# Four graph convolutions: products in another order, and the mean, skip and layer norm of each chunk moved into the loop

## The chip, the cores and the metric

The kernel runs on one core of a Trainium2 chip. The time is the device time of one execution in microseconds (us). The core has five engines that run side by side and meet through semaphores: TensorE (PE in the profile; PEld is its weight load), VectorE (DVE), ScalarE (ACT), GpSimd (POOL) and SyncE (SP), which here only issues transfers. Matrix products land in PSUM, a memory of eight banks of 512 floats per partition, that DVE and ACT read and POOL can't.

## What is computed

Four graph networks one after another on 3125 nodes with 64 features and 100000 edges. The change is about the second, four transformer convolutions:

```python
def transformer_conv(h, src, dst, Wq, bq, Wk, bk, Wv, bv, Ws, bs):
    q = h @ Wq + bq;  k = h @ Wk + bk;  v = h @ Wv + bv
    logits = sum(q[dst] * k[src], axis=-1) / sqrt(64)
    e = exp(logits - segment_max(logits, dst)[dst])
    a = e / segment_sum(e, dst)[dst]
    return segment_sum(a[:, None] * v[src], dst) + h @ Ws + bs

h = relu(layernorm(transformer_conv(x, ...), ln0_g, ln0_b))
for i in range(3):
    hi = transformer_conv(h, ...)
    h = relu(layernorm(hi + h, ln_g[i], ln_b[i]))
x = layernorm(x + h)          # plain layer norm, no gain
```

## The kernel before

The graph is handled as a dense matrix. For every pair of a target node (row) and a source node (column) a table `logs` in main memory holds the logarithm of the number of edges between them (a very negative number where there is none). A convolution then is dense attention, scores + `logs`, with 25 chunks of 128 target rows against all 3125 source columns. `conv_phase` (L1104) runs once for each of the four convolutions, l = 0 to 3, and each engine has its own program in it. A phase ends with a barrier of all engines (L104).

**Preparation.** PE turns h (25 transposes, L1152), DVE copies all of it to `hT` (L1233), PE makes the queries of all nodes (L1161), ACT copies them to `qT` (L1308), then the keys (L1161, L1310), then values and skip product together (L1165), which DVE copies to `v` and `res` (L1236, L1237). Each of these uses seven banks, so each waits for the copy before it. The weights come by 14 transfers that SP issues at the start of the phase (L1137 to L1140); SP's loads of `logs` follow (L932). The scores of chunks 0 and 1 come ahead of the loop.

**Loop.** In the turn for chunk c, PE transposes the exponentials of c in seven groups (L993), multiplies them with the values (`apply`, L1011), and in between makes the scores of c+2 (L1178, L1181, `look`). DVE copies three of the seven groups out of PSUM (L1081, `vector_odd`), ACT four (L1031). DVE adds `logs` to the scores and finds the row maximum (L1067, `vector_peak`, then `vector_neg`, L1073 and L1076); ACT takes the exponential (L1037). At the end DVE copies the weighted sums of c to `sums` (L1085), and PE's first `apply` of c+1 waits for that copy. In convolutions 1 to 3 three chunks make one turn of a hardware loop. In convolution 0 the 25 chunks are written out one by one, and `logs` is made on the way: POOL gathers two rows of running counts per target (L960, L964), DVE subtracts them (L974, `counts`), ACT takes the logarithm (L980), DVE tidies it (L986), SP stores it (L927).

**Tail.** When all 25 chunks are done PE folds the two halves of every sum together (25 products, `fold_sums`, L1019), and DVE works on all 25 chunks at once, [128, 1600] per instruction: division by the sum of exponentials (L1101), skip (L1287, L1289), layer norm (L727 to L735, with a square root on ACT, L741), gain and offset (L1297, L1298), clamp (L1299). Convolution 3 adds x and does a second layer norm.

Of the kernel before, what the change touches and what calls it, by code (L numbers as in the profile page):

```python
# [15 lines left out]
F32 = mybir.dt.float32  # L16
# [727 lines left out]
def node_phase(nc, io, dram, keep):  # L744


    with phase(nc, "nd") as ph:
# [17 lines left out]
        loaded, got, joined, turned, copied, mm, acted, dv, rows_in = (ph.sem(n) for n in (  # L765
            "loaded", "got", "joined", "turned", "copied", "mm", "acted", "dv", "rows_in"))
# [4 lines left out]
        def _(sp):  # L771
# [10 lines left out]
            sp.dma_start(b5[:, :], column(io["L0_gnn_b5"])).then_inc(loaded, 16)  # L782

# [88 lines left out]
class Softmax:  # L872


    def __init__(self, nc, ph, dram, l, ring, buffers, unroll, ahead, counts=False, by_scalar=(0, 2, 4, 6), by_vector=(1, 3, 5)):
# [9 lines left out]
        self.sums = ph.sb("sums", [P, NP])  # L885
        self.fold = ph.sb("fold", [P, F])
        self.parts, self.den = ph.sb("parts", [P, 2 * NC]), ph.sb("den", [P, NC])
# [65 lines left out]
    def pool_counts(self, pool, upto, before):  # L953
# [13 lines left out]
        for c in range(NC):  # L967
            gather(c)

# [133 lines left out]

def conv_phase(nc, io, dram, keep, l):  # L1104

    with phase(nc, f"c{l}") as ph:

        kT, qT = ph.sb("kT", [P, NP]), ph.sb("qT", [P, NP])
        wq, wk, wvs = ph.sb("wq", [P, 2 * F]), ph.sb("wk", [P, 2 * F]), ph.sb("wvs", [P, 2 * F])
        q_st = [ph.sb(f"q_st{u}", [P, P]) for u in range(3)]  # L1110
        res = ph.sb("res", [P, NC, F])
        gain, offset = ph.sb("gain", [P, F]), ph.sb("offset", [P, F])
        sm = Softmax(nc, ph, dram, l, ring=3, buffers=3, unroll=3, ahead=2, counts=(l == 0))
        mid, square, agg = (t[:, 0:NC * F].rearrange("p (c f) -> p c f", f=F) for t in sm.xs)
        w = norm_scratch(ph, mid, square)
# [3 lines left out]
        (blank, loaded, turned, copied, mm, acted, staged, scored, dv) = (ph.sem(n) for n in (  # L1119
            "blank", "loaded", "turned", "copied", "mm", "acted", "staged", "scored", "dv"))  # L1120
        block = ph.block()
        if l == 0:
            W = {k: io[f"L1_gnn_W{k}0"] for k in "qkvs"}
            B = {k: io[f"L1_gnn_b{k}0"] for k in "qkvs"}
            g_d, b_d = io["L1_gnn_ln0_g"], io["L1_gnn_ln0_b"]
        else:
            W = {k: io[f"L1_gnn_W{k}"][l - 1] for k in "qkvs"}
            B = {k: io[f"L1_gnn_b{k}"][l - 1, :] for k in "qkvs"}
            g_d, b_d = io["L1_gnn_ln_g"][l - 1, :], io["L1_gnn_ln_b"][l - 1, :]
        h = keep["x"] if l == 0 else keep["h"]  # L1130

        @block.sync
        def _(sp):
            sp.wait_ge(blank, 1)
            for to, pair in ((wq, "qq"), (wk, "kk"), (wvs, "vs")):
                for lo, of in zip((0, F), pair):
                    sp.dma_start(to[0:F, lo:lo + F], W[of]).then_inc(loaded, 16)  # L1137
                    sp.dma_start(to[F:AUG, lo:lo + F], row(B[of])).then_inc(loaded, 16)
            sp.dma_start(gain[:, :], row(g_d).to_broadcast([P, F])).then_inc(loaded, 16)
            sp.dma_start(offset[:, :], row(b_d).to_broadcast([P, F])).then_inc(loaded, 16)  # L1140
            sm.load(sp)

        @block.gpsimd
        def _(pool):

            if l == 0:
                sm.pool_counts(pool, keep["upto"], keep["upto_before"])

        @block.tensor
        def _(pe):  # L1150
            for c in range(NC):
                ins = pe.transpose(flat[0:F, P * c:P * c + P], h[:, c, :], keep["ident"][:, :])  # L1152
            ins.then_inc(turned, 1)
            pe.wait_ge(loaded, 16 * 14)
            pe.wait_ge(copied, 1)
            for n, weight in enumerate((wq, wk)):
                if n:
                    pe.wait_ge(acted, n)
                for k in range(0, NP, SW):
                    m = min(SW, NP - k)  # L1160
                    ins = pe.matmul(flat[:, k:k + m], weight[:, :], hT[:, k:k + m], start=True, stop=True)  # L1161
                ins.then_inc(mm, 1)
            pe.wait_ge(acted, 2)
            for c in range(NC):
                ins = pe.matmul(flat[:, P * c:P * c + P], hT[:, P * c:P * c + P], wvs[:, :], start=True, stop=True)  # L1165
            ins.then_inc(mm, 1)
            pe.wait_ge(copied, 2)
# [17 lines left out]
            for c in range(2):  # L1185
                for b in range(NS):
                    scores(c, c, b, fresh=(c == 0 and b < 2))

            def body(c, i):
# [14 lines left out]
                look(0)  # L1204
                look(1)
# [9 lines left out]
                look(3)  # L1215
                apply(4)
# [3 lines left out]
            sm.loop(pe, body)  # L1220
            sm.fold_sums(pe)

        @block.vector
        def _(dve):
            for t in (wq, wk, wvs):
                ins = dve.memset(t[F:P, :], 0.0)
            ins.then_inc(blank, 1)
            dve.memset(hT[F:P, :], 1.0)
# [950 lines left out]
```

## Time and profile before

| | us |
|---|---|
| median of 3 runs | 4413.01 (4412.38 to 4413.60) |
| the profiled execution, its own time | 4417.68 |
| its span, first to last instruction | 4415.9 |
| the four convolutions, first to last instruction | 1384.9 to 2861 of the span |
| PE, DVE, ACT, POOL busy over the span | 2842.1, 2988.6, 1238.1, 1820.7 |

The profile is one execution. An engine's busy time is that of its instructions; a matmul's end is modelled, and a float32 product is two records. The granted clock is the share of TensorE's full clock that it was given: 1.00 is 2.4 GHz, 0.50 is 1.2 GHz. Where a row ends with `[a <-b]`, the engine had been idle for a us, and b released it.

### The profile page before, as it was taken

Reading aid. Unit: us, or ns where it says so; the run is one execution under the profiler, and the core shown is the slowest. Engines: PE = TensorE matmul, PEld = TensorE weight load, DVE = VectorE, ACT = ScalarE, POOL = GpSimd, SP = SyncE. Lnnn points to the kernel's source line nnn. Section 1 sums busy time; section 2 is a strip of 40 time slices with the busy share of each in tenths; the row PEclk is TensorE's granted clock in tenths of the full one; section 3 lists DMA queues with packets and bytes.
Section 4 is the critical chain, followed back from the end, with each engine's and each line's share of the span. In section 5 each row is a group of like instructions: output and inputs, shape, how many; then the busy total and the mean of one; then the engine's idle time right before and its main releaser. Section 6 shows DMA issues by size and latency. Waiting matters only on the chain. (4 is left out here: it accounts for less than half of the span.)

```text
span 4415.9 us, 59376 instructions
## 1 busy us (share of the span) xinstructions
PE 2842.1 (64%) x19382; PEld 2072.4 (47%) x19382; DVE 2988.6 (68%) x4550; ACT 1238.1 (28%) x1942; POOL 1820.7 (41%) x1799
## 2 busy tenths in 40 slices
PE   1055555555525577689789789634766767774497
PEld 1033333333313344456556556423656656663365
DVE  9477777777532788746646556627778778784796
ACT  0011111111111577445345345300111111111284
POOL 4577777777740122000000000047777777771000
PEclk9977777777756798899899899855877877877698
DMA  5066666666621688344144134124566556561252
GB/s 186 22 152 169 165 169 176 172 172 166 152 47 76 251 325 316 146 158 159 51 155 159 68 140 160 42 51 90 106 118 119 108 115 123 108 123 36 84 201 88
DMA packets 736961, 598.41 MB, mean 136 GB/s; under 512 B 485479, under 2 KB 675748, under 8 KB 713324
## 3 DMA queue, kind: packets, MB, share of 16 engines
q1 hardware_dynamic: 462650, 389.91, 31.2%
q0 software_dynamic: 62880, 140.49, 11.4%
q10 hardware_dynamic: 211282, 66.03, 6.2%
q8 instruction: 92, 1.51, 0.1%
q14 instruction: 57, 0.47, 0.0%
HBM read 395.62 MB, written 200.61 MB: 135 GB/s over the span
## 5 line engine op out<-in xcount | busy, mean ns | idle before, releaser
L498 POOL DMA_INDIRECT ms_got_s<-table_src,ms_st_src x782 | 798.1, 1021 | 246.3 <-issue 235.8
L1588 POOL DMA_INDIRECT sh_got_s<-sheaf_src,sh_st_src x782 | 772.5, 988 | 243.3 <-issue 237.7
L1067 DVE CUSTOM_DVE_ANT_0 c_xs<-c_pa,c_logs 128x1024 f32<-128x1024 f32 (+1 forms) x400 | 379.2, 968 | 196.3 <-PE c_pa L1178 116.6
L126 POOL DMA_INDIRECT spread<-dst_tab,first_idx x25 | 24.3, 970 | 1131.6 <-DVEq L100 1124.3
L1011 PE MATMUL c_pa<-c_esT,c_v 128*64 128x128 f32 (+1 forms) x5000 | 400.9, 287 | 85.9 <-DVE c_esT L1081 59.4
L1770 PE MATMUL sh_pin<-ident,sh_term 128*128 128x128 f32 x3200 | 416.5, 298 | 24.9 <-DVEq L1686 24.9
L1770 PEld LDWEIGHTS sh_pin<-ident,sh_term 128*128 128x128 f32 x3200 | 414.1, 215 | 26.4 <-DVEq L1686 26.4
L1011 PEld LDWEIGHTS c_pa<-c_esT,c_v 128*64 128x64 f32 (+1 forms) x5000 | 278.7, 139 | 224.5 <-issue 119.8
L1178 PE MATMUL c_pa<-c_kT,c_q_st 64*128 64x512 f32 (+1 forms) x800 | 344.4, 552 | 43.1 <-DVE c_peaks L1067 27.6
L993 PE MATMUL c_pa<-ident,c_xs 128*128 128x128 f32 x2500 | 370.7, 287 | 0.0
L1037 ACT ACTIVATE c_xs<-c_xs,c_neg 128x1536 f32<-128x1536 f32 x200 | 317.7, 1589 | 57.9 <-DVE c_neg L1076 57.7
L628 PE MATMUL ms_pc<-ms_hot_l,ms_hot_x 128*125 128x256 bf16 (+1 forms) x1408 | 204.2, 305 | 198.6 <-DVE ms_hot_l L532 198.3
L1181 PE MATMUL c_pa<-c_kT,c_q_st 64*128 64x512 f32 x600 | 327.1, 655 | 0.0
L628 PEld LDWEIGHTS ms_pc<-ms_hot_l,ms_hot_x 128*125 128x125 bf16 x1408 | 168.3, 176 | 326.1 <-issue 326.0
L549 DVE TENSOR_TENSOR ms_sums<-ms_pc,ms_sums 125x256 f32<-125x256 f32 x704 | 297.6, 423 | 27.7 <-DVE ms_run_max L573 9.6
L993 PEld LDWEIGHTS c_pa<-ident,c_xs 128*128 128x128 f32 x2500 | 276.6, 143 | 71.3 <-issue 71.1
L1031 ACT ACTIVATE c_esT<-c_pa 128x512 f32<-128x512 f32 (+1 forms) x400 | 203.9, 513 | 374.2 <-PE c_pa L993 373.5
L1081 DVE COPY c_esT<-c_pa 128x512 f32<-128x512 f32 x300 | 206.7, 689 | 135.8 <-PE c_pa L993 135.4
L1786 PE MATMUL sh_pout<-ident,sh_run 128*128 128x128 f32 x400 | 86.9, 357 | 235.0 <-ACT sh_out_t L1849 235.0
L1681 DVE TENSOR_TENSOR sh_term<-sh_got_s,sh_pin 128x2048 f32<-128x2048 f32 x104 | 230.9, 2281 | 0.9
L1178 PEld LDWEIGHTS c_pa<-c_kT,c_q_st 64*128 64x128 f32 x800 | 139.5, 195 | 185.2 <-issue 135.1
L1701 DVE TENSOR_TENSOR_SCAN sh_run<-sh_cont,sh_run,sh_pin 128x512 f32<-128x512 f32 x100 | 128.0, 1280 | 107.7 <-PE sh_pin L1770 104.0
(365 smaller groups left out, 5016.4 us busy)
## 6 DMA issues: line engine op xcount, KB each, us to landing
c_logs<-logs SPq DMA_DIRECT2D x75, 1562.5 KB, 6.5
prefix<-ms_sums SPq DMA_DIRECT2D x44, 1792.0 KB
logs<-c_logs SPq DMA_DIRECT2D x25, 1562.5 KB, 7.9
at_logs<-logs SPq DMA_DIRECT2D x25, 1562.5 KB
runs<-ms_out_t ACTq DMA_DIRECT2D x200, 128.0 KB
sh_cont<-cont SPq DMA_DIRECT2D x100, 256.0 KB
sums<-sh_out_t ACTq DMA_DIRECT2D x100, 256.0 KB
ms_seq<-in_dst_seq SPq DMA_DIRECT2D x200, 64.1 KB
```

Of the source, the lines that this page charges most:

```text
L498: pool.indirect_dma_start(got_s[u][:, i, q, :], None, dram["table_src"], bass.IndirectOffsetOnAxis(st_src[u][:, i, q:q + 1].bitcast(U32), ...
L549: dve.tensor_tensor(sums[u][:, at:at + 2, :], pc[j % 4][0:ND5 * HI, 2 * g:2 * g + 2, :], base.to_broadcast([ND5 * HI, 2, LOW]), ALU.add).t ...
L628: ins = pe.matmul(pc[j % 4][0:ND5 * HI, i:end, :], hot_x[k % 2][:, 4 * h + i, 0:ND5 * HI], hot_l[k % 2][:, 4 * h + i, :].rearrange("p (o n ...
L993: ins = pe.transpose(self.pa[0:m, 4 + g % 3, P * j:P * j + P], self.xs[i % self.ring][:, P * k:P * k + m], ident)
L1011: ins = pe.matmul(self.pa[lo:lo + F, 7, 0:P], self.v[0:m, k, :], self.esT[0:m, k, :], start=(k < 2), stop=(k >= NC - 2), tile_position=(0, ...
L1037: act.activation(part, part, ACT.Exp, bias=self.neg[i % self.unroll][:, 0:1], accum_out=self.parts[:, ds(c * 2 + h, 1)]).then_inc(self.exp ...
L1067: dve.tensor_tensor_reduce(xs[:, lo:lo + m], scores(b, lo, m), logs[:, lo:lo + m], 1.0, -3e38, ALU.add, ALU.max, self.peaks[:, b:b + 1]).t ...
L1178: ins = pe.matmul(pa[:, 2 * (b % 2), 0:min(m, SW)], q[0:F, :], kT[0:F, lo:lo + min(m, SW)], start=True, stop=True, tile_position=(0, 0))
L1181: ins = pe.matmul(pa[:, 2 * (b % 2) + 1, 0:m - SW], q[F:P, :], kT[F:P, lo + SW:lo + m], start=True, stop=True, tile_position=(F, 0))
L1588: pool.indirect_dma_start(got_s[r][:, 4 * i + k, :], None, dram["sheaf_src"], bass.IndirectOffsetOnAxis(st_src[u][:, i, k:k + 1].bitcast(U ...
L1681: s.mark(dve.tensor_tensor(terms[k][:, :, :].rearrange("p t (a h) -> p t a h", a=4), got_s[r][:, :, 2 * H16 + H16 * b:2 * H16 + H16 * (b + ...
L1770: ins = pe.matmul(pin[j % 2][:, P * (i % 4):P * (i % 4) + P], term[:, 4 * i + 2 * k:4 * i + 2 * k + 2, :].rearrange("p t f -> p (t f)"), k ...
```

## The change

It touches `conv_phase` alone, and what it needs of its helpers. `attention_phase`, which uses the same `Softmax`, keeps its old way.

1. *Order of the preparation.* The copies go bank by bank instead of over seven banks. PE transposes seven groups, each with a semaphore of its own; ACT and DVE copy them out in turns. The keys come first, with the first bank of queries ahead of them; odd banks of keys use the other half of the array's columns, so that they land in partitions 64 to 127. The other six banks of queries and the seven banks of values and skip stand between the scores of chunks 0 and 1 (`more_q`, `vs_product`). The values are copied by DVE (`values`), which adds the skip h there and then.
2. *Mean, skip and layer norm in the loop.* `finish` does this for one chunk: in turn c for chunk c-1, on DVE, behind `vector_neg` and ahead of the copy of the sums. PE folds chunk c-1 with one product (`fold`) behind the scores of the turn, into bank 3. Mean and variance come from `bn_stats` and `bn_aggr`; 1/sqrt(variance) comes from POOL, as a power (`root`). Convolution 3 has two of these per chunk. `look(1)` waits until `finish` has read bank 3 (`read_back`). The last chunk's `finish` stands behind the loop. The loop of convolutions 1 to 3 now peels chunk 0 off.
3. *Weights a layer ahead.* Two sets of tiles; the 12 transfers for convolution l+1 are issued by SP at the start of convolution l, ahead of the loads of `logs`, those of convolution 0 in the node phase.
4. *Constants.* The row of ones for the biases is written by POOL rather than DVE, ahead of POOL's gathers in convolution 0.

```diff
         @block.sync
         def _(sp):
-            sp.wait_ge(blank, 1)
-            for to, pair in ((wq, "qq"), (wk, "kk"), (wvs, "vs")):
-                ...
-            sp.dma_start(gain[:, :], row(g_d).to_broadcast([P, F])).then_inc(loaded, 16)
-            sp.dma_start(offset[:, :], row(b_d).to_broadcast([P, F])).then_inc(loaded, 16)
+            if l < 3:
+                load_conv_weights(sp, io, keep["conv"][(l + 1) % 2], l + 1, weighted)
             sm.load(sp)
+            if l < 3:
+                sp.wait_ge(weighted, 16 * CONV_LOADS)
 
         @block.gpsimd
         def _(pool):
+            pool.memset(hT[F:AUG, :], 1.0).then_inc(blank, 1)
+            ...
+            def root(n):
+                pool.wait_ge(spread_known, n)
+                pool.tensor_scalar(variance[:, :], moments[:, 1:2], LN_EPS, None, ALU.add).then_inc(guarded, 1)
+                pool.wait_ge(guarded, n)
+                pool.tensor_tensor(rstd[:, :], variance[:, :], power[:, :], ALU.pow).then_inc(rooted, 1)
 
             if l == 0:
-                sm.pool_counts(pool, keep["upto"], keep["upto_before"])
+                sm.pool_counts(pool, keep["upto"], keep["upto_before"], lambda c: root(c - 5) if c > 5 else None)
+                for n in range(NC - 5, NC + 1):
+                    root(n)
+            else:
+                ...
+                with pool.Fori(0, NC * NORMS):
+                    ...
+                    root(now)
 
         @block.tensor
         def _(pe):
...
+            pe.wait_ge(blank, 2)
+            flipped(0)
+            q_product(0)
+            for g in range(NG):
+                lo, m = BANKS[g]
+                half = F * (g % 2)
+                flipped(g)
+                pe.matmul(pa[half:half + F, g, 0:m], weights["k"][:, :], hT[0:AUG, lo:lo + m], start=True, stop=True,
+                          tile_position=(0, half)).then_inc(k_made, 1)
...
+            first(0)
+            pe.wait_ge(k_even, 2)
+            first(1)
+            more_q(1)
+            more_q(2)
+            first(2)
+            more_q(3)
+            first(3)
+            more_q(4)
+            scores(1, 1, 0)
+            more_q(5)
+            more_q(6)
+            scores(1, 1, 1)
+            vs_product(0)
+            vs_product(1)
+            scores(1, 1, 2)
+            vs_product(2)
+            vs_product(3)
+            scores(1, 1, 3)
+            for g in (4, 5, 6):
+                vs_product(g)
+            pe.wait_ge(vs_out, NG)
+            pe.sem_inc(read_back, 1)
+
+            def fold(c, i):
+                pe.wait_ge(read_back, c + 1)
+                if type(c) is int and c + 3 >= NC:
+                    pe.wait_ge(sm.peaked, NC * NS)
+                pe.matmul(pa[:, 3, 0:F], sm.sums[:, P * (i % 3):P * (i % 3) + P], sm.fold[:, :], start=True, stop=True).then_inc(sm.folded, 1)
...
                 look(0)
+                if i:
+                    pe.wait_ge(read_back, c)
                 look(1)
...
                 look(2)
                 look(3)
+                if i:
+                    fold(last, i - 1)
                 apply(4)
...
         @block.vector
         def _(dve):
...
+            def moments_of(s, x, n):
+                s.do(dve.bn_stats(stats[:, :], x))
+                dve.sem_inc(halved, 1)
+                dve.bn_aggr(moments[:, :], stats[:, :]).then_inc(spread_known, 1)
+                dve.wait_ge(spread_known, n)
...
+            def finish(c, i):
+                s = Steps(dve, dv, c * PER)
+                ...
+                dve.wait_ge(sm.ready, 1)
+                dve.wait_ge(sm.exped, c * 2 + 2)
+                s.do(dve.tensor_scalar(den[:, :], sm.parts[:, ds(c * 2, 1)], sm.parts[:, ds(c * 2 + 1, 1)], 1e-30, ALU.add, ALU.max))
+                s.do(dve.reciprocal(den[:, :], den[:, :]))
+                dve.wait_ge(sm.folded, c + 1)
+                s.do(dve.scalar_tensor_tensor(a, pa[:, 3, 0:F], den[:, 0:1], chunk(res), ALU.mult, ALU.add))
+                dve.sem_inc(read_back, 1)
+                moments_of(s, a, c * NORMS + 1)
+                s.do(dve.scalar_tensor_tensor(b, a, moments[:, 0:1], weights["gain"][:, :], ALU.subtract, ALU.mult))
+                dve.wait_ge(rooted, c * NORMS + 1)
+                s.do(dve.scalar_tensor_tensor(a, b, rstd[:, 0:1], weights["offset"][:, :], ALU.mult, ALU.add))
+                if l < 3:
+                    s.do(dve.tensor_scalar(chunk(keep["h"]), a, 0.0, None, ALU.max))
+                else:
+                    s.do(dve.scalar_tensor_tensor(b, a, 0.0, chunk(keep["x"]), ALU.max, ALU.add))
+                    moments_of(s, b, c * NORMS + 2)
+                    dve.wait_ge(rooted, c * NORMS + 2)
+                    s.do(dve.tensor_scalar(chunk(keep["x"]), b, moments[:, 0:1], rstd[:, 0:1], ALU.subtract, ALU.mult))
...
                 if sm.has(c + 2):
                     sm.vector_neg(dve, c + 2, i + 2)
                 logs(1)
-                sm.vector_out(dve, c, i)
+                if i:
+                    finish(last, i - 1)
+                sm.vector_sums(dve, c, i)
                 if l == 0 and sm.has(c + 4):
                     sm.vector_counts(dve, c + 4)
 
-            sm.loop(dve, body)
-            s = Steps(dve, dv)
-            sm.vector_mean(dve, s, agg)
-            ...
-            norm_vector(dve, s, w, 1, res[:, :, :], agg)
-            ...
+            loop(dve, body)
+            finish(NC - 1, NC - 1)
```

## Rows read from the trace of the kernel before

**Rows 1.** Preparations of convolutions 0, 1: window, length, busy PE PEld DVE ACT POOL, clock, DMA, GB/s.

```profile
1384.88:1489.60 104.72, 43.74 (x159) 24.89 (x159) 42.10 (x40) 26.52 (x22) 12.30 (x10) 0.65 0.48 189
...
1866.47:1922.79 56.32, 38.84 (x145) 23.12 (x147) 18.64 (x29) 11.46 (x12) 0.00 (x0) 0.77 0.31 116
```

**Rows 2.** Stages, the loops of convolutions 0 and 1.

```profile
1476.30:1840.60 364.30, 278.09 (x2198) 182.86 (x2197) 298.55 (x405) 253.40 (x307) 68.49 (x42) 0.90 0.77 296
...
1922.10:2168.60 246.50, 246.12 (x2214) 168.43 (x2212) 151.03 (x339) 132.64 (x219) 0.00 (x0) 1.00 0.38 138
```

**Rows 3.** Stages, the tails of convolutions 0 to 3.

```profile
1840.58:1866.47 25.89, 5.79 (x50) 5.69 (x51) 18.70 (x17) 0.23 (x1) 0.00 (x0) 0.64 0.00 1
...
2165.99:2196.45 30.46, 8.62 (x50) 8.43 (x51) 20.52 (x18) 0.23 (x1) 0.00 (x0) 0.54 0.00 0
2495.63:2523.29 27.66, 5.79 (x50) 5.68 (x51) 20.53 (x18) 0.23 (x1) 0.00 (x0) 0.64 0.00 0
...
2821.72:2861.39 39.67, 5.83 (x51) 5.72 (x52) 32.13 (x26) 0.51 (x3) 0.00 (x0) 0.61 0.00 0
```

**Rows 4.** Timeline from convolution 0 to 1: start, length, engine, line, operation, out<-in.

```profile
1864.30 0.99 DVE L1299 TENSOR_SCALAR h<-c_xs 128x1600 f32<-128x1600 f32 x1
...
1866.47 5.41 PE L1152 MATMUL c_pa<-ident,h 128*64 128x128 f32 x25 [20.04 <-PEq L104]
```

**Rows 5.** Timeline of convolution 1's preparation; the last is a transfer row, landing last.

```profile
1873.82 1.39 SPq L932 DMA_DIRECT2D c_logs<-logs  x3
...
1877.80 7.66 PE L1161 MATMUL c_pa<-c_esT,c_wq 128*128 128x512 f32 x14 [5.91 <-DMA c_offset<-in_L_gnn_ln_b]
...
c_logs<-logs SPq DMA_DIRECT2D x3, 1562.5 KB, 8.2
```

**Rows 6.** Timeline of DVE in convolution 0's preparation, and a transfer row, landing last.

```profile
1442.01 6.73 DVE L974 TENSOR_TENSOR c_logs<-c_logs,c_before 128x3125 f32<-128x3125 f32 x2
1455.73 3.42 DVE L974 TENSOR_TENSOR c_logs<-c_logs,c_before 128x3125 f32<-128x3125 f32 x1 [6.99 <-DMA c_before<-prefix,upto_before]
...
c_before<-prefix,upto_before POOLq DMA_INDIRECT x4, 10.2
```

**Rows 7.** Timeline of one chunk in convolution 1's loop.

```profile
2071.86 0.15 DVE L1076 TENSOR_SCALAR c_neg<-c_neg 128x1 f32<-128x1 f32 x1
2071.99 0.29 DVE L1085 COPY c_sums<-c_pa 128x128 f32 x1
...
2072.71 0.69 DVE L1081 COPY c_esT<-c_pa 128x512 f32<-128x512 f32 x1 [0.43 <-PE c_pa L993]
...
2074.96 0.85 PEld L1011 LDWEIGHTS c_pa<-c_esT,c_v 128*64 128x64 f32 x16 [0.76 <-issue]
...
2082.74 0.69 DVE L1081 COPY c_esT<-c_pa 128x512 f32<-128x512 f32 x1 [0.34 <-PE c_pa L993]
```

**Rows 8.** Timeline of two chunks in convolution 0's loop; last a stage of it.

```profile
1650.67 0.28 DVE L1085 COPY c_sums<-c_pa 128x128 f32<-128x128 f32 x1
...
1652.26 3.01 POOL L964 DMA_INDIRECT c_before<-prefix,upto_before  x1 [0.30 <-issue]
...
1655.12 0.66 PE L1011 MATMUL c_pa<-c_esT,c_v 128*64 128x128 f32 x8 [2.05 <-DVE c_esT L1081]
...
1667.21 0.28 DVE L1085 COPY c_sums<-c_pa 128x128 f32<-128x128 f32 x1
...
1681.15 0.28 DVE L1085 COPY c_sums<-c_pa 128x128 f32<-128x128 f32 x1
...
1656.70:1663.40 6.70, 5.43 (x26) 3.16 (x26) 3.89 (x5) 6.63 (x9) 0.00 (x0) 0.50 1.00 418
```

**Rows 9.** Groups of instructions: line, shapes, count, busy us, mean ns, idle before.

```profile
L222 POOL TENSOR_SCALAR_AFFINE_SELECT ident<-ident 128x128 f32<-128x128 f32 x1 | 0.3, 283 | 0.3 <-POOL ident L219 0.3
...
L1092 DVE TENSOR_TENSOR c_fold<-ident 128x64 f32<-128x64 f32 x4 | 0.9, 225 | 0.1
```

More of the change, by code:

```diff
@@ L951, in load, with pool_counts @@
                 again(c % n)
-    def pool_counts(self, pool, upto, before):
+    def pool_counts(self, pool, upto, before, after):
         def gather(c):
@@ L1114, in conv_phase @@
-        mid, square, agg = (t[:, 0:NC * F].rearrange("p (c f) -> p c f", f=F) for t in sm.xs)
-        w = norm_scratch(ph, mid, square)
+        sm = Softmax(nc, ph, dram, l, ring=3, buffers=3, unroll=3, ahead=2, counts=(l == 0), whole=False)
+        joined = [ph.sb(f"joined{u}", [P, F]) for u in range(2)]
+        den, stats, moments = ph.sb("den", [P, 1]), ph.sb("stats", [P, 6]), ph.sb("moments", [P, 2])
+        rstd, variance, power = (ph.sb(n, [P, 1]) for n in ("rstd", "variance", "power"))
@@ new lines, in conv_phase, with loop @@
+        NORMS = 2 if l == 3 else 1
+        BANKS = [(SW * b, min(SW, NP - SW * b)) for b in range(NG)]
+        Q_BANK = {0: 7, 1: 4, 2: 5, 3: 6, 4: 7, 5: 4, 6: 5}
+        VS_BANK = (6, 7, 4, 5, 6, 7, 4)
+        def loop(eng, body):
+            if l == 0:
+                for c in range(NC):
+                    body(c, c, c - 1)
+                return
+            body(0, 0, -1)
+            turns = (NC - 3) // 3
+            with eng.Fori(0, turns) as it:
+                for i in range(1, 4):
+                    body(it * 3 + i, i, it * 3 + (i - 1))
+            for c in range(3 * turns + 1, NC):
+                body(c, c, c - 1)
@@ L1163, in _, with flipped @@
[L1163 to L1167, printed above, removed]
+            for g in range(NG):
+                for k, m in GROUPS[g]:
+                    ins = pe.transpose(flat[0:F, P * k:P * k + P], h[:, k, :], keep["ident"][:, :])
+                ins.then_inc(turned, 1)
+            def flipped(g):
+                pe.wait_ge(flipped_odd if g % 2 else flipped_even, g // 2 + 1)
@@ L1183, in scores, with first, body @@
                 ins.then_inc(scored, 1)
[L1185 to L1189, printed above, removed]
+            def first(b):
+                pe.wait_ge(k_even, b + 1)
+                pe.wait_ge(k_odd, min(b + 1, 3))
+                scores(0, 0, b, fresh=(b < 2))
+            first(0)
[26 more added lines that the diff above has]
+                pe.matmul(pa[:, 3, 0:F], sm.sums[:, P * (i % 3):P * (i % 3) + P], sm.fold[:, :], start=True, stop=True).then_inc(sm.folded, 1)
+            def body(c, i, last):
                 def look(b):
@@ L1218, in body @@
                 apply(6)
-            sm.loop(pe, body)
-            sm.fold_sums(pe)
+            loop(pe, body)
+            pe.wait_ge(sm.summed, NC + 1)
+            fold(NC - 1, NC - 1)
         @block.vector
         def _(dve):
[L1225 to L1228, printed above, removed]
             if l == 0:
@@ L1318, in _ @@
+            for g in (0, 2, 4, 6):
+                lo, m = BANKS[g]
+                act.wait_ge(k_made, g + 1)
+                act.activation(kT[0:F, lo:lo + m], pa[0:F, g, 0:m], ACT.Copy).then_inc(k_even, 1)
+            stage(1, 1)
+            stage(2, 2)
             if l == 0:
```

196 lines of the change are left out of this document (125 added, 71 removed).

## The prediction

> **What bounds the kernel now.** I read the clocked stages first: stretches cut at the conv phases, with the busy time of every engine. Each of the four convolutions has three parts. In its preparation (first transpose to first copy of a loop) no engine is full: 56.3 us in convolution 1, of which PE works 38.8 at a mean clock of 0.77, and 104.7 us in convolution 0 [rows 1]. In the loop of convolution 1 (2 and 3 are alike) PE is busy from end to end at clock 1.00, DVE only 151 of 246.5 us; in the loop of convolution 0 DVE is the fuller one, 298.6 of 364 us [rows 2]. In the tail (last sums to the first PE work of the next phase) PE and DVE take turns over whole 128x1600 tensors: 25.9, 30.5, 27.7 and 39.7 us [rows 3]. So preparation and tail are serial, 340 us together, and the change thins them; but it puts the tail's work into the loops, where PE or DVE is already the bound. The sign hangs on how that work, chunk by chunk, compares with what the two ends give back.
>
> **Tails.** What goes: 25 fold products, some ten DVE passes of about 1.8 us, a square root on ACT. What stays is one chunk's `finish` behind the last sums. I need its length F. Steps on DVE follow one another through their own semaphore: the second small step of `vector_neg` starts and its successor 0.13 us later [rows 7]; an op on 128x64 takes 0.225 [rows 9]. Sum, semaphore included: denominator 0.2, reciprocal 0.2, the product read from PSUM 0.4 (a PSUM copy of 128x128 takes 0.29 [rows 7], and it waits on two semaphores), statistics 0.4, aggregation 0.3, making 1.5; then POOL must add and raise to a power; then scale 0.25, clamp 0.2, hand-over 0.1. The trace has no such POOL pair. The nearest row is a POOL op on 128x128 of 0.28 that started 0.3 after its own predecessor [rows 9]. So two waits of 0.3 and two ops of at most 0.28, on one column rather than 128: between 0.6 and 1.2; I take 0.9, nearer the row's wait than its op. F = 1.5+0.9+0.55, 2.9 us; with bounds 2.4 (every step 0.1 less, POOL 0.6) and 3.5. Convolution 3 runs statistics and POOL a second time: 4.75 (4.0 to 5.7). In a tail, `finish` of chunk 23 now stands ahead of the last sums on DVE, and its copy for the last chunk: late by 0.7 for the previous sums and 1.4 for these; then fold 0.4, the rest of `finish` 2.3, the barrier 1.15 as now (0.99 us op at 1864.30, PE at 1866.47 [rows 4]): about 6. Saved: 20+24.5+21.7, and 39.7-11.5 = 28.2 in convolution 3, where the two `finish` cost 1.9 more each. Sum 94.
>
> **Preparations.** The weights wait for 14 transfers issued behind the barrier; PE stood 5.91 us for the last of them [rows 5]. They now come a layer ahead, in the cover of a loop that moves 138 GB/s [rows 2]; their price stays on SP's queue, where 12 issues now stand ahead of the `logs` loads of convolutions 1 and 2 (in 0 nothing waits behind them). The 14 of before put those loads at 1873.82, 7.35 us after PE's first transpose [rows 4, 5]; 12 make 6.3. The median landing is 8.2 for three loads [rows 5], the first of them some 7: at 13.5 us. The first peak cannot come sooner on PE: 25 transposes 5.4 [rows 4], then eight products at 7.66/7 each at mixed clock [rows 5], 0.9 to 1.1 each, 13 to 14 with the score. Equal, so the loads cost nothing, 3 us if they are late. After that PE has the other queries, the values and two chunks of scores, with no wait that is longer than PE's own next product, since every copy is now one bank. So PE's own work is what is left: 38.8 us, of which all at full clock would make 38.8x0.77 = 30 [rows 1]. I take 33, nearer the floor as the idle gaps go; the ends are 30 and 39. Saved: 23 in each of convolutions 1 to 3 (17 to 26), 69. In convolution 0 PE isn't the bound: `counts` of chunk 0 starts at 1442, 57 us in, only because DVE sat behind the values, and the third waited 7 us for a gather that the first one released [rows 6]. DVE now reaches `counts` after its three key copies at about 13 us; POOL's memset of 3200 columns delays the gathers: 25 times the 0.28 of its 128-column op would be 7 [rows 9], no cost is the other end, I take 3.5. So the first pair is issued by 6.5 us and lands in about 10 [rows 6], at 16.5; `counts` of 3.4 releases the next gather, which lands 10 later, and the third `counts` starts at 32 instead of 71. From there to the loop's first copy it is 33.9 now (1455.73 to 1489.60 [rows 1, 6]); queries and values add 4. That makes 70 instead of 104.7, saved 35 (25 to 42).
>
> **Loops of 1 and 2.** PE gains one fold product per chunk: two records and one semaphore gap, 0.4 us, on a path that is full: 10.03 (first copies at 2072.71 and 2082.74 [rows 7]) becomes 10.43. `finish` sits on DVE between `vector_neg` and the sums copy; behind it are queued the sums and the first transposed copy (L1081), and PE waits for both with the products of the next chunk. When does that bite? The copy would start 0.2 after the sums, so it ends at 2071.99+F+0.9. Its product is the second half of the x16 group that starts at 2074.96 [rows 7], at 2075.4, plus 0.4 for the fold. So PE feels nothing up to F = 2.85. With 2.9 the chunk costs 0.45; 22 chunks, 10 us a layer, 20 for both (F 3.5: 46). The last two chunks stand in the tail.
>
> **Loop of 3.** F 4.75 is 1.9 above the cover: 10.43+1.9, 2.3 more per chunk, 51 us for 22. PE stands 1.9 us in one piece. In convolution 0 it stands 2.05 ahead of a product while DVE runs `counts`, and the stretch just behind has a granted clock of 0.50, the lower level [rows 8]. That makes one period 16.54 (sums at 1650.67 and 1667.21) and the next, to 1681.15, 13.94: a fall costs 2.5 us [rows 8]. I let it happen in a quarter of the chunks: 13 us. Together 64 (40 to 105).
>
> **Loop of 0.** No slack: DVE's order is sums, `counts` (3.4 [rows 6]), copies, peaks, logs, and `finish` is added whole. 21 chunks x 2.9 = 61. PE also waits twice now, for the sums behind `finish` and for the copy behind `counts`, 3.7 us in the second wait alone. That is longer than the wait after which the clock fell, so I expect the long period in every chunk, not in every second: 16.5+2.9 against a mean of 364.3/24 = 15.2 [rows 2], 4.2 x 21 = 88 (61 with the present mix, 36 if the clock held throughout, 110 with a slow POOL).
>
> First what a row shows: a gather's issue on POOL takes 3.01 us while DVE runs `counts`, which has two SBUF inputs [rows 8]. The Trainium skill, GPSIMD Engine Reference, section 1 (Specifications), says why: POOL's SBUF interfaces are shared with VectorE and contend with instructions that have two SBUF inputs; this trace agrees. It speaks against this change: DVE's next step inside `finish` has two SBUF inputs and runs beside the root on POOL. Under it each root would be later by that step's 0.225 us, 125 roots, up to 28 us more.
>
> **Sum.** -94 -69 -35 +20 +64 +88 = -26 us. The profiled execution took 4417.7 us (span 4415.9), 4.7 above the median of the runs shown; 4417.7-26-4.7 = 4387 against 4413.
>
> **Rivals.** (a) *The clock falls in convolution 3's loop in every chunk.* Place: PE's wait for the first copy behind `finish`. It decides from an idle of about 2.05 us [rows 8], that is F of 4.9, 0.15 above my value. For it: two POOL round trips that no row prices. Against it: 1.9 is less, and PE is otherwise full in this loop, where in convolution 0 it isn't. Price 22x2.5-13 = 42 more: 4429, slower. (b) *`finish` is shorter than its steps added* (2.4 and 4.0) and convolution 0 keeps its mix of periods: 21x2.4 = 50, 18 for 1 and 2, 22x1.55 = 34; 70 less cost: 4317. For it: the bounds above; against: DVE's chains show each step's full wait. (c) *The preparation doesn't overlap as it says*: banks handed over between PE, ACT and DVE cost a wait each, PE's clock stays low through them. Half of 104 is lost: 4439. For it: PE's clock is 0.65 to 0.77 there now. (d) *POOL is held by DVE*, as its 3.01 us issue was [rows 8]: 125 roots, each late by a step of 0.225 [rows 9], 4387+28 = 4415, no change.
>
> **How the numbers follow.** My forecast 4387 (4372 to 4402 by itself) 0.32; (a) 0.23; (b) 0.25; (c) 0.12; (d) 0.08. A measurement here can tell about 0.2%, 9 us, from no change: faster is below 4404, slower above 4422. Faster: 0.29 of the forecast, all of (b), some 0.04 of the rest: 0.58. Slower: 0.17 of (a), 0.07 of (c), 0.02 of (d): 0.26. Same: 0.16. Range: from near (b) to beyond (c), leaving the tails of both: 4322 to 4445.
>
> **What would show it.** In the profile after: tails of 5 to 12 us; preparations of about 33 and 70; the period of convolutions 1 and 2 at 10.4 to 10.6, of 3 at 12 to 13, of 0 at 18 to 19.5 with a clock near 0.8; `finish` from its first step to the sums copy 2.9 and 4.7. DVE steps closer than 0.2 us, a POOL pair beyond 1.2, or a loop of 1 above 11 would make it wrong; so would `logs` that land after the first score.

## The result, and the profile after

The changed kernel takes 4459.25 us (median of four, 4450.26 to 4465.33) against 4413.31 beside it: a ratio of 1.010, 95% interval 1.008 to 1.012. It is slower; the forecast was 4387, and 4445 the end of its range. The profiled execution took 4463.09, span 4461.3, so 45.4 us more span than before. The same stages as before (bounded by first transpose, first copy of a loop, last sums copy, first PE work of the next phase), worked out from the start times of those instructions in both traces:

| us | preparation | loop | tail |
|---|---|---|---|
| convolution 0 | 104.7 → 77.7 | 350.7 → 404.5 | 26.2 → 8.1 |
| convolution 1 | 56.3 → 45.9 | 242.9 → 275.3 | 30.8 → 4.8 |
| convolution 2 | 55.9 → 46.2 | 242.9 → 276.9 | 28.0 → 5.0 |
| convolution 3 | 55.2 → 29.9 | 242.9 → 341.1 | 40.0 → 7.1 |
| all four | -72.6 | +218.4 | -100.0 |

That is +45.8; the rest of the kernel moved by -0.4. All three signs came as forecast; the loops took more than the two ends gave. In what follows an engine stands when it is idle, a fall is a stretch in which the granted clock is at its lower level, and a period is the time from one sums copy to the next. First the windows of these stages, preparation and loop of convolutions 0, 1 and 3, then the tail of 1 (length, busy PE PEld DVE ACT POOL, clock, DMA share, GB/s):

```profile
1381.45:1459.13 77.68, 44.98 (x159) 26.09 (x159) 41.13 (x52) 28.41 (x35) 12.19 (x12) 0.58 0.64 254
1459.13:1863.64 404.51, 298.05 (x2217) 196.01 (x2217) 331.98 (x587) 246.13 (x302) 67.82 (x88) 0.88 0.68 254
1871.74:1917.60 45.86, 41.88 (x141) 24.81 (x142) 17.47 (x42) 12.26 (x23) 2.82 (x2) 0.61 0.47 178
1917.60:2192.88 275.28, 258.11 (x2237) 173.00 (x2235) 189.96 (x522) 131.11 (x217) 19.35 (x48) 0.99 0.32 117
2525.64:2555.53 29.89, 28.91 (x141) 17.18 (x142) 17.17 (x41) 12.13 (x23) 2.83 (x2) 0.90 0.63 242
2555.53:2896.67 341.14, 275.20 (x2237) 188.04 (x2235) 208.42 (x593) 131.29 (x218) 38.30 (x96) 0.93 0.27 96
...
2192.88:2197.66 4.78, 0.49 (x2) 0.33 (x3) 2.03 (x9) 0.00 (x0) 0.84 (x3) 0.56 0.00 0
```

Three readings. The preparations of 1 and 3 run the same PE instructions, yet one takes 45.9 us at clock 0.61 and the other 29.9 at 0.90 (before: 56.3 at 0.77 [rows 1]). In the loop of 1, PE was busy for all of the time [rows 2]; now it is busy 258 of 275 us, so it waits. The loop of 3 has the same PE instructions as that of 1 and takes 66 us more.

**One chunk in the loop of convolution 1.** The timeline of DVE, POOL and PE (start, length, engine, line, operation; in brackets the idle time and its releaser):

```profile
2050.97 0.21 DVE L1421 TENSOR_SCALAR c_den<-c_parts 128x1 f32 x1
...
2052.36 0.18 DVE L1407 BATCH_NORM_AGGREGATE c_moments<-c_stats 128x2 f32<-128x6 f32 x1 [0.15 <-DVE c_stats L1405]
...
2052.58 0.28 DVE L1427 SCALAR_TENSOR_TENSOR c_joined<-c_joined,c_moments,conv_gain 128x64 f32<-128x64 f32 x1
2052.70 0.24 POOL L1200 TENSOR_SCALAR c_variance<-c_moments 128x1 f32<-128x1 f32 x1 [10.26 <-DVE c_moments L1407]
...
2053.03 0.57 POOL L1202 TENSOR_TENSOR c_rstd<-c_variance,c_power 128x1 f32<-128x1 f32 x1
...
2053.70 0.28 DVE L1429 SCALAR_TENSOR_TENSOR c_joined<-c_joined,c_rstd,conv_offset 128x64 f32<-128x64 f32 x1 [0.84 <-POOL c_rstd L1202]
2054.11 0.20 DVE L1431 TENSOR_SCALAR h<-c_joined 128x64 f32 x1
2054.43 0.29 DVE L1099 COPY c_sums<-c_pa 128x128 f32<-128x128 f32 x1
...
2054.64 0.68 DVE L1086 COPY c_esT<-c_pa 128x512 f32<-128x512 f32 x1
...
2054.78 0.93 PE L1016 MATMUL c_pa<-c_esT,c_v 128*64 128x128 f32 x10 [0.54 <-DVE c_sums L1099]
```

From the denominator (2050.97) to the sums copy (2054.43) `finish` takes 3.46 us. POOL's add and power are 0.24 and 0.57, and from the end of the aggregation (2052.54) to the DVE step that needs the root (2053.70) its leg is 1.16; DVE fits one step of its own into it, the scale by the gain. PE stands 0.54 us for the sums. Before, the sums followed `vector_neg` by 0.13 us [rows 7].

**The preparation of convolution 1**, SP's first and last issues, PE's last score of its first run, the first peak, and PE's next score:

```profile
1871.70 0.47 SPq L1138 DMA_DIRECT2D conv_wk<-in_L_gnn_Wk  x1
...
1877.56 0.43 SPq L936 DMA_DIRECT2D c_logs<-logs  x1
...
1881.85 0.59 PE L1272 MATMUL c_pa<-c_kT,c_q_st 64*128 64x512 f32 x1
...
1886.17 1.23 DVE L1072 CUSTOM_DVE_ANT_0 c_xs<-c_pa,c_logs 128x1024 f32<-128x1024 f32 x1 [5.10 <-DMA c_logs<-logs]
...
1887.56 1.19 PE L1269 MATMUL c_pa<-c_kT,c_q_st 64*128 64x512 f32 x1 [3.21 <-DVE c_peaks L1072]
```

The twelve weight issues push the first load of `logs` to 1877.56, 5.8 us after PE's first transpose, and DVE starts on it at 14.4. PE had the scores of the first two peaks ready at 10.7, made two more banks of queries, and then stood 3.21 us, since its next score waits for the first peak. Two windows, before the clock's fall in that stand and from it on:

```profile
1876.10:1886.20 10.10, 8.25 (x34) 3.06 (x32) 2.79 (x5) 5.25 (x12) 0.00 (x0) 1.00 0.69 255
1886.30:1920.30 34.00, 31.97 (x96) 19.46 (x98) 13.68 (x35) 7.68 (x12) 0.00 (x0) 0.50 0.42 161
```

From there the granted clock is at the lower level, 1.2 GHz, for 34 us, with PE busy 32 of them.

### The profile page after: what moved, and what is told of

Its sections match the earlier page's. It is cut to its first block and busy times, and to the rows that moved or that the text cites. A ratio compares the mean times of both kernels' runs of the same rounds, so it can differ in the third digit from the quotient of the medians.

```text
span 4461.3 us, 62178 instructions
## 1 busy us (share of the span) xinstructions
PE 2895.4 (65%) x19382; PEld 2092.9 (47%) x19382; DVE 3080.9 (69%) x5401; ACT 1237.3 (28%) x1983; POOL 1911.4 (43%) x2057
## 5 line engine op out<-in xcount | busy, mean ns | idle before, releaser
L1016 PE MATMUL c_pa<-c_esT,c_v 128*64 128x128 f32 (+1 forms) x5000 | 427.3, 297 | 200.4 <-DVE c_sums L1099 128.3
L1200 POOL TENSOR_SCALAR c_variance<-c_moments 128x1 f32<-128x1 f32 x125 | 30.8, 247 | 999.8 <-DVE c_moments L1407 999.8
L1016 PEld LDWEIGHTS c_pa<-c_esT,c_v 128*64 128x64 f32 (+1 forms) x5000 | 290.2, 144 | 358.4 <-issue 153.0
L998 PE MATMUL c_pa<-ident,c_xs 128*128 128x128 f32 x2500 | 393.4, 299 | 3.3 <-DVE c_res L1381 2.5
L998 PEld LDWEIGHTS c_pa<-ident,c_xs 128*128 128x128 f32 x2500 | 297.5, 151 | 79.3 <-issue 78.9
L1961 PE MATMUL sh_pout<-ident,sh_run 128*128 128x128 f32 x400 | 85.8, 354 | 242.9 <-ACT sh_out_t L2024 242.9
```

The source lines that it names most:

```text
L998: ins = pe.transpose(self.pa[0:m, 4 + g % 3, P * j:P * j + P], self.xs[i % self.ring][:, P * k:P * k + m], ident)
L1016: ins = pe.matmul(self.pa[lo:lo + F, 7, 0:P], self.v[0:m, k, :], self.esT[0:m, k, :], start=(k < 2), stop=(k >= NC - 2), tile_position=(0, ...
```

## The experiments

Theory: PE waits in the loops for the sums and the first transposed copy, which stand behind a `finish` longer than a cover of about 2.85 us; in the preparations of 1 and 2 the logs come late and the clock falls. Each run names its rival. Times are medians beside the kernel before on the same chip (4412 to 4415).

**1. Logs ahead of the weights.**

```diff
-            if l < 3:
-                load_conv_weights(sp, io, keep["conv"][(l + 1) % 2], l + 1, weighted)
-            sm.load(sp)
+            ...
+            sm.load(sp, weights_ahead)
```

`load` now issues the first three loads of `logs`, then the weights, then its loop of loads; convolution 0 keeps its order.

> Only the order on SP's queue at the start of convolutions 1 and 2 is changed: the three loads of logs are issued ahead of the twelve loads of the next layer's weights. Theory: in the changed kernel the first logs land 14.1 us after PE's first transpose, PE has its first scores at 10.3 and stands 3.2 us, and behind that stand the granted clock is 0.5 for 34 us; so the preparations of 1 and 2 go from 46 us to the 30 of convolution 3 (which issues no weights), and the whole from 4459 to about 4427. Rival (the preparation is slow because PE hands banks to ACT and DVE and waits for them, wherever the logs are): both stay near 45, the whole within 3 us of 4459.

Measured: 4428.3, 31 less than the changed kernel; preparations of 1 and 2: 30.0 and 29.8. The preparation of 1:

```profile
1878.23:1908.22 29.99, 29.01 (x141) 17.50 (x142) 17.18 (x41) 12.26 (x23) 2.83 (x2) 0.90 0.69 258
...
1888.24 1.23 DVE L1073 CUSTOM_DVE_ANT_0 c_xs<-c_pa,c_logs 128x1024 f32<-128x1024 f32 x1 [0.67 <-PE c_pa L1277]
```

The first peak is now released by PE, not by the transfer, 10.0 us in, and the clock stays at 0.90 on average. So a first peak 4.4 us earlier was worth 16 us in each: the stand itself and the slower clock behind it. The rival is out.

**2. No root on POOL.**

```diff
+                dve.tensor_scalar(rstd[:, :], moments[:, 1:2], LN_EPS, 1.0, ALU.add, ALU.mult).then_inc(rooted, 1)
-            def root(n):
-                ...
```

The kernel leaves out the root; POOL issues its gathers only.

> The root is left out: rstd is var + eps, one small step of DVE, and POOL has no part in finish (so the layer norms are not those of the reference). Theory (PE waits for what finish takes beyond 2.85 us on DVE): finish goes from 3.5 to about 2.9 in convolutions 0 to 2 and from 5.5 to about 4.0 in 3. Periods of 1 and 2 from 11.2 to 10.45, of 3 from 13.7 to about 11.7 with no fall of the clock, of 0 by 0.6; 16 + 16 + 45 + 13 = 90 us less, about 4369. Rival (the cost is PE's own: the fold product and the waits for its read back): periods of 1 and 2 stay near 11.1, and the whole falls by less than 20 us.

Measured: 4355.7, 13 less than expected, of which 7 are shorter tails that the expectation had left out. `finish` is 2.72 in convolution 1 and 3.8 in 3; the mean period of the 22 full chunks is 10.6 in 1 and 2 (10.4, and 10.7 where a turn of the hardware loop ends) and 11.75 in 3. In convolution 0 it fell by 0.47 only; there the clock is low for 130 us of the loop, in the changed kernel for 99 (summed from the traces' clock records, as everywhere below). One chunk of 3, PE's two waits, and the loop of 3:

```profile
2623.95 0.66 PE L1016 MATMUL c_pa<-c_esT,c_v 128*64 128x128 f32 x8 [0.95 <-DVE c_sums L1099]
2624.79 0.66 PE L1016 MATMUL c_pa<-c_esT,c_v 128*64 128x128 f32 x8 [0.18 <-DVE c_esT L1086]
...
2506.07:2790.69 284.62, 257.50 (x2237) 172.74 (x2235) 213.29 (x642) 131.19 (x217) 0.00 (x0) 1.00 0.32 114
```

PE still stands 1.1 us, and the clock holds. The periods of 1 to 3 are the theory's; the rival is out.

**3. The power twice.**

```diff
+                pool.tensor_tensor(again[:, :], variance[:, :], power[:, :], ALU.pow).then_inc(halved_root, 1)
+                pool.wait_ge(halved_root, n)
                 pool.tensor_tensor(rstd[:, :], variance[:, :], power[:, :], ALU.pow).then_inc(rooted, 1)
```

> POOL raises to the power twice, one after the other, so its leg is about 0.65 us longer and nothing else is changed. Theory: every 0.65 us comes out at PE one for one: 22 x 0.65 = 14 us more in each of convolutions 0, 1 and 2, 29 in convolution 3, and there PE's stand goes from 2.6 to 3.9 us, with falls of the clock in more of its chunks (up to 2 us for each that has none now, 30 us): 4459 + 71 = 4530, up to 4560. Rival (POOL's leg is hidden, PE's own work is the bound): within 10 us of 4459.

Measured: 4591.0, 31 beyond the expectation's upper end. Periods of 1 and 2 grew by 0.6, as expected, of 0 by 0.8. In 3 the period went from 14.0 to 17.0, in every chunk. Two chunks' first products in 3, a window of one period, and the loop of 3:

```profile
2754.88 1.97 PE L1016 MATMUL c_pa<-c_esT,c_v 128*64 128x128 f32 x16 [3.89 <-DVE c_sums L1099]
...
2771.89 1.99 PE L1016 MATMUL c_pa<-c_esT,c_v 128*64 128x128 f32 x16 [3.87 <-DVE c_sums L1099]
...
2755.00:2772.00 17.00, 13.13 (x93) 9.11 (x95) 8.64 (x25) 5.42 (x9) 2.69 (x6) 0.80 0.25 94
...
2608.48:3017.50 409.02, 313.26 (x2237) 217.69 (x2235) 209.97 (x593) 131.10 (x217) 64.57 (x144) 0.81 0.22 80
```

The undisturbed period of 3 in the changed kernel is 13.3 on average; 1.3 more for two roots is 14.6, so a fall in every chunk, here of 6.8 us, costs 2.4 a period.

**4. The preparation alone.**

```diff
-                if i:
-                    finish(last, i - 1)
-                sm.vector_sums(dve, c, i)
+                sm.vector_out(dve, c, i)
```

Behind the loop stand `fold_sums`, `vector_mean` and `norm_vector` again, as before the change.

> The new preparation and the weights a layer ahead stay; mean, skip and layer norm stand behind the loop for all chunks at once, as before. Theory: loops of 10.03 and 14 to 16.5 us a chunk and tails of 26 to 40 us as before, preparations of 78, 46, 46 and 30 as in the changed kernel: 4413 - 27 - 10 - 10 - 25 = about 4340, faster than both. Rival (the earlier start is given back in the loop, which then waits for logs or for gathers): preparations as said, but the loops longer, within 10 us of 4413.

Measured: 4336.7, a ratio of 0.982 (0.981 to 0.984). Loops of 345, 245, 245 and 243 us, preparations 77, 45, 46 and 30, tails as before. So the whole loss of the change comes from moving `finish` into the loops: 4459 - 4337 = 122 us, net of what it saves in the tails.

**5. finish in parts.**

```diff
                 sm.vector_odd(dve, c, 5)
+                if i:
+                    first_part(last)
                 peak(2)
...
-                if i:
-                    finish(last, i - 1)
                 sm.vector_sums(dve, c, i)
+                if i:
+                    second_part(last)
```

`first_part` goes from the denominator to the scale by the gain, `second_part` from the product with the root to the clamp; convolution 3 has a `third_part` behind `peak(0)`. PE's fold product moves ahead of the third score.

> finish is cut in parts that stand in DVE's own gaps, with the same steps: denominator to scale by the gain ahead of the third peak (the fold product moves ahead of the third score on PE for it), the rest behind the sums copy, convolution 3's last step behind the first peak of the next chunk; so no DVE step waits for POOL with the sums queued behind it. Theory (what hurt is that the sums stood behind a whole finish, not the added work): periods of 1 and 2 from 11.3 to about 10.45 (10.03 and one fold), of 3 from 14.0 to about 10.6, no falls of the clock in 3, and about 0.8 less in 0: 20 + 20 + 75 + 17 = 130 us less than 4459, about 4330. Rival (the added steps themselves fill DVE or PE): 1 and 2 at 11 or more, 3 above 12, the whole above 4400.

Measured: 4336.6. Periods of 10.2 in 1, 2 and 3. The loops of 1 and 3:

```profile
1925.44:2174.88 249.44, 248.88 (x2237) 171.54 (x2235) 186.99 (x520) 131.18 (x217) 18.83 (x47) 1.00 0.36 129
...
2511.27:2761.26 249.99, 248.03 (x2237) 170.94 (x2235) 201.07 (x589) 131.31 (x218) 37.05 (x93) 1.00 0.37 132
```

The same instructions, placed where DVE had gaps, and PE is full again, in convolution 3 too, 91 us less. Convolution 0 went the other way, its period from 17.3 to 17.7 where 16.5 was expected; its clock is at the lower level for 147 of 412 us against 99 of 405 in the changed kernel, mostly 6.8 us a chunk instead of 3.4. The trace shows a wait there of the kind that the run was meant to remove:

```profile
1645.58 0.18 DVE L1410 BATCH_NORM_AGGREGATE c_moments<-c_stats 128x2 f32<-128x6 f32 x1
...
1649.39 1.30 POOL L968 DMA_INDIRECT c_before<-prefix,upto_before  x1 [0.30 <-issue]
...
1651.72 0.28 DVE L1442 SCALAR_TENSOR_TENSOR c_joined<-c_joined,c_rstd,conv_offset 128x64 f32<-128x64 f32 x1 [1.66 <-POOL c_rstd L1203]
...
1656.34 1.12 PE L1016 MATMUL c_pa<-c_esT,c_v 128*64 128x128 f32 x8 [5.11 <-DVE c_esT L1086]
```

The variance is known at 1645.76, but in convolution 0 POOL's program has two gathers ahead of this root, and the first waits until 1648.02 for DVE's last peak. POOL is through with them at 1650.69 only; DVE stands 1.66 us for the root, with `counts` and the first copy queued behind it, and PE 5.11 us. DVE's wait is 1.66 in 18 chunks of this loop. No run has the root ahead of the gathers, so what this costs of the 17.7 isn't measured.

**6. Preparation and logs first**, runs 4 and 1 together.

> The run with the new preparation and the old batched tail (4337), with the logs loads issued ahead of the weights as well. Theory: the two gains stand in different stages and add up: 16 us in each of convolutions 1 and 2, 4337 - 32 = 4305. Rival (logs that come early are waited for elsewhere): less than 15 us of it remain.

Measured: 4306.2, a ratio of 0.976. The gains add.

**7. All that paid**: logs first, `finish` in parts in 1 to 3, the batched tail in 0.

> New preparation, logs ahead of the weights, the batched tail in convolution 0, where DVE is the bound, and finish in parts in the loops of 1 to 3, where DVE has gaps. Theory: convolution 0 448 us as with the batched tail, 1 and 2 about 30 + 255 + 5 = 290 each, 3 about 298: 4332 - 68 = about 4267, faster than either kernel and than the batched tail throughout (4305). Rival (work moved into the loops costs there what it saves in the tails): no less than 4305.

Measured: 4250.8, a ratio of 0.963 (0.960 to 0.966): faster than both kernels. Convolutions 0 and 3 as wholes:

```profile
1382.46:1831.00 448.54, 318.98 (x2379) 208.70 (x2379) 349.57 (x464) 276.58 (x338) 79.75 (x53) 0.85 0.71 273
...
2400.11:2690.05 289.94, 277.39 (x2379) 188.42 (x2380) 222.32 (x646) 143.55 (x241) 42.84 (x102) 0.98 0.38 139
```

**8. Sums ahead of finish.**

```diff
-                if i:
-                    finish(last, i - 1)
                 sm.vector_sums(dve, c, i)
+                if i:
+                    finish(last, i - 1)
```

> The sums copy stands ahead of the whole finish on DVE, nothing else is changed. Theory (PE waits for two copies, the sums and, 0.4 us of its own work later, the first transposed copy of the next chunk, and whatever order the steps have, that copy stays behind finish): the sums come 3.5 us earlier, the copy only follows the end of finish, PE stands at the second product instead of the first: periods of 1 and 2 between 10.9 and 11.4, convolution 3 13 to 14, the whole 4430 to 4470. Rival (only the sums matter to PE): periods of 1 and 2 about 10.4, of 3 about 11.5, the whole near 4330.

Measured: 4491.6, 32 more than the changed kernel and 22 beyond the expectation's upper end. Periods of 1 and 2 are 11.2 to 11.6. One chunk of 1, the two first products:

```profile
2059.50 0.66 PE L1016 MATMUL c_pa<-c_esT,c_v 128*64 128x128 f32 x8
...
2059.96 0.69 DVE L1086 COPY c_esT<-c_pa 128x512 f32<-128x512 f32 x1
...
2060.71 0.66 PE L1016 MATMUL c_pa<-c_esT,c_v 128*64 128x128 f32 x8 [0.55 <-DVE c_esT L1086]
```

PE no longer waits for the sums; it waits as long for the copy. The rival is out. In convolution 3 the clock was low for 69 us of the loop (48 in the changed kernel), and the tails are 3 to 5 us longer, which the expectation had left out.

**9. The fold product alone**, on run 4.

```diff
+                if i:
+                    ...
+                    pe.matmul(pa[:, 3, 0:F], sm.sums[:, 0:P], sm.fold[:, :], start=True, stop=True)
```

> The run with the new preparation and the batched tail (4337), with one fold product per chunk more on PE inside the loop, on one chunk's sums and its result not used: the price of PE's added work alone. Theory: PE is full in the loops of 1 to 3 and gets 0.37 us a chunk, 22 chunks in each, convolution 0 nothing: 4337 + 24 = 4361, periods 10.4. Rival (the product lies in a wait of PE for a copy): periods stay 10.03, within 5 us of 4337.

Measured: 4363.7; periods of 10.38 in 1, 2 and 3 and unchanged in 0. One more product behind the scores costs its 0.35 us on a full PE. In run 5, where it stands ahead of the third score, the period is 10.2, so there it costs only half as much.

## Why the prediction was wrong

The mechanism held: in the loops of 1 to 3 PE pays for what `finish` takes beyond its cover. Three steps failed. F was put at 2.9 us and measured 3.46, most of all in POOL's leg; late `logs` were to cost nothing, 3 us at most, and cost 16 in each of two preparations; and the long period that was expected in every chunk of convolution 0 didn't come. Forecast and measured, the change of each term in us:

| term | forecast | measured |
|---|---|---|
| tails | -94 | -100 |
| preparations of 1 to 3 | -69 | -46 |
| preparation of 0 | -35 | -27 |
| loops of 1 and 2 | +20 | +66 |
| loop of 3 | +64 | +98 |
| loop of 0 | +88 | +54 |

**Tails: right.** 4.8 to 8.1 us are left; 5 to 12 were said. Two figures of the working are off, without consequence: preparations and tails come to 397 us together, not 340, and 6 and twice 1.9 make 9.8 for the tail of convolution 3, not 11.5.

**F, the step that failed.** It was put at 2.9, with 3.5 as the far end; it measured 3.46. The part up to the statistics was right (1.5 forecast, 1.57 measured). The POOL leg was 0.9 forecast and 1.16 measured: I had priced two ops at no more than the 0.28 of a 128-column one [rows 9], since one column is less work, but the power takes 0.57 on one column. The rest was 0.55 forecast, 0.73 measured: the scale's successor starts 0.41 behind it, not 0.25. The threshold of 2.85 fits: run 2 with F 2.72 has the 10.4 of the fold alone (run 9), and at 3.46 PE stands 0.54. By my own "F 3.5: 46 for both" the two loops should have cost 46; they cost 66. Two things were missing, some 10 us in both loops together. A loop that ends with the sums ends one `finish` later, so the first period of convolution 1 is 13.9, 2.7 more than the next. And every third period of the hardware loop is 11.5 instead of 11.1, since DVE's jump at the end of a turn now lies on the path:

```profile
2031.79 0.29 DVE L1099 COPY c_sums<-c_pa 128x128 f32<-128x128 f32 x1
2032.31 0.69 DVE L1086 COPY c_esT<-c_pa 128x512 f32<-128x512 f32 x1 [0.22 <-issue]
```

The copy follows the sums by 0.52 here, of which 0.22 are idle without a wait that the profile shows, and by 0.21 in the other chunks. The last two chunks, which the prediction had left to the tail, add another 5, and the loops' first sums, which came up to 1.7 us later than before, 2.5.

**Loop of 3.** F was forecast 4.75 and measured 5.47 (2771.70 to 2777.17 in one chunk): the second POOL leg is 1.15. 10.43 + 5.47 - 2.85 = 13.05; chunks without a fall take 13.2 to 13.3, and 13.6 at the end of a turn, 13.3 on average. The clock's part was put at 13 us, a fall in a quarter of the chunks; it fell 12 times, for 48 us of this loop. Over chunks without a fall at the same place of a turn, those with one took 0.9 to 2.4 us more, 12 in all: that term was right. In run 1, with falls of 31 us, the same count gives 5, and the loop is 6.8 shorter. That makes 22 x 3.3 = 73 for length, 12 for the clock and 2.5 for the first period; the other 10 are the last two chunks, 12.3 and 11.2 against 6.7 and 6.9, which I had left to the tail.

**Rival (a)** gave the right side for part of the reason. It decided from PE standing 2.05 us for the first copy, where every chunk should see a fall. Two chunks of this loop, and a window over both; then, from the kernel before, the second chunk of [rows 8] and a window over it:

```profile
2710.18 1.18 PE L1016 MATMUL c_pa<-c_esT,c_v 128*64 128x128 f32 x16 [2.71 <-DVE c_sums L1099]
2723.37 1.25 PE L1016 MATMUL c_pa<-c_esT,c_v 128*64 128x128 f32 x16 [2.64 <-DVE c_sums L1099]
...
2698.70:2736.00 37.30, 29.94 (x253) 19.68 (x251) 23.97 (x71) 16.25 (x27) 4.79 (x12) 1.00 0.36 128
...
1671.47 0.66 PE L1011 MATMUL c_pa<-c_esT,c_v 128*64 128x128 f32 x8 [2.31 <-DVE c_esT L1081]
...
1667.30:1681.00 13.70, 9.69 (x89) 6.30 (x87) 12.52 (x17) 10.15 (x14) 0.80 (x1) 1.00 0.90 347
```

PE stood 2.7, for the sums and not for the copy, and the clock held. It had held at 2.31 before, too, so the length of a single stand doesn't decide it. With stands of 1.1 no chunk of this loop saw a fall (run 2), with 2.6 to 2.7 about half of them, with 3.9 every one (run 3); what decided between those with the same stand, none of these runs shows. The price of 2.5 [rows 8] holds for falls of 6.8 us (2.4 here and in run 3); the more frequent falls of 3.4 us cost 0.9 to 1.5.

**Preparations of 1 to 3.** For the convolution whose queue has no weights, the floor of 30 was exact (29.9). For 1 and 2, two steps failed together. The logs were put at 13.5 us, and DVE started on them at 14.4: that was nearly right. PE's first peak was put at 13 to 14; run 1 has it at 10.0, since PE was at full clock from 4.3 us on where I had charged a "mixed clock" (1.00 in the window from 1876.10). So the two weren't equal; and "3 us if they are late" counted the wait and not what follows it: the clock fell, and PE worked 34 us at the lower level. That is 16 us each, as run 1 shows.

**Preparation of 0.** The third `counts` was put at 32 us and started at 31.5. From there to the loop 38 was said and 46 came. PE had waited for `counts`, and its clock was at 0.50 through the products behind it:

```profile
1424.58:1455.44 30.86, 30.09 (x92) 18.57 (x92) 14.67 (x33) 8.16 (x11) 3.74 (x4) 0.50 0.56 219
```

That the slower clock made the 8 us is read from this row alone; no run separates it.

**Loop of 0: the step "the long period in every chunk" failed**, in the kernel's favour. The clock does fall in nearly every chunk (21 stretches in 25 chunks), but the period is mostly the short one and a `finish`: 13.94 [rows 8] + 3.2 = 17.1. In the long period of before, DVE stood 2.80 us ahead of its third peak for scores that the slow clock had made late, in the short one 0.91. Now the clock falls earlier against DVE's list, in the chunk below 3.8 us behind the sums instead of 6.0 [rows 8], and mostly for 3.4 us instead of 6.8, so that it is back before those scores are due; the peak that waited starts straight behind the copy. First the two peaks of before, then a chunk of now:

```profile
1663.81 1.23 DVE L1067 CUSTOM_DVE_ANT_0 c_xs<-c_pa,c_logs 128x1024 f32<-128x1024 f32 x1 [2.80 <-PE c_pa L1178]
1677.76 1.23 DVE L1067 CUSTOM_DVE_ANT_0 c_xs<-c_pa,c_logs 128x1024 f32<-128x1024 f32 x1 [0.91 <-PE c_pa L1178]
...
1630.30:1633.60 3.30, 2.83 (x16) 2.29 (x16) 2.18 (x5) 3.30 (x3) 0.00 (x0) 0.50 1.01 430
1633.80:1643.60 9.80, 8.64 (x67) 5.25 (x67) 8.44 (x19) 7.21 (x10) 3.24 (x4) 1.00 0.62 220
...
1636.40 0.68 DVE L1086 COPY c_esT<-c_pa 128x512 f32<-128x512 f32 x1
1637.07 1.23 DVE L1072 CUSTOM_DVE_ANT_0 c_xs<-c_pa,c_logs 128x1024 f32<-128x1024 f32 x1
```

The chunks with falls of 6.8 us or more take 17.5 to 18.9, those with 3.4 us 17.1 to 17.5. Why falls of both lengths occur, no run explains.

This error of 34 us and that of the loop of 3, equal and opposite, hid one another; what is left of the miss of 72 is the loops of 1 and 2 (46) and the preparations (31), less 6 of the tails.

**Rivals (b) and (c).** `finish` was not shorter. The preparations did fall short, by 31 us of the 104, but not through banks handed between engines, as (c) had it: with the logs there in time (run 1) nothing of it remains in 1 to 3; in 0 there are the 8 us above. **Rival (d)**, POOL held by DVE: POOL's add takes 0.24 us beside DVE's two-input step in convolution 1 and 0.22 where DVE runs nothing, as the second root of convolution 3; the power, behind that step, takes 0.57 in both. The Trainium skill, GPSIMD Engine Reference, section 1 (Specifications), says that POOL's SBUF interfaces are shared with VectorE and contend with VectorE instructions that have two SBUF inputs; on one column, with 0.16 us of overlap, 0.02 us is all that this chunk shows of it. The row behind this rival is mixed itself: in the trace of before, the issue of the first of two gathers takes 0.94 us wholly beside `counts` (at 1575.73), as it does alone, and only that of the second is long.

## What to carry to other kernels

Work that moves from a batched tail into a loop is priced by whoever waits for what stands behind it on its engine. Count every hand-over between engines in its length, and place its parts in that engine's gaps, so that no step waits for another engine with a copy queued behind it. The same steps made convolutions 1 to 3 some 86 us slower in one piece (the changed kernel against run 4, from the spans of loops and tails) and the kernel 55 us faster in parts there (run 7 against run 6). A step that is given to another engine also waits for what that engine's program has ahead of it, as the root did behind the gathers in run 5. Moving loads out of a wait only helps if they aren't issued ahead of something that is needed sooner. And a short stand of TensorE is charged with the slower clock behind it, which can cost several times the stand: 16 us for 3.2 in run 1.

## What was not expected of the hardware

POOL's power of a 128x1 column takes 0.57 us and its add 0.25 (the mean of 125 of each):

```profile
L1202 POOL TENSOR_TENSOR c_rstd<-c_variance,c_power 128x1 f32<-128x1 f32 x125 | 70.9, 567 | 10.4
L1200 POOL TENSOR_SCALAR c_variance<-c_moments 128x1 f32<-128x1 f32 x125 | 30.8, 247 | 999.8 <-DVE c_moments L1407 999.8
```

With the waits on both sides a round trip from DVE over POOL is 1.16 us. And after a stand the clock came back at very different times: in the loops mostly after 3.4 or 6.8 us, in the preparation of convolution 1 after 34, though PE was busy 32 of them. What makes that difference none of these runs shows.
